# Records as the stationary operand in two 64-column halves of the array, in a kernel that sorts edges while it sums them

## The diff under test

The placing matmuls swap their operands: the records, padded with zeros from 50 to 64 columns, are stationary, and `slot_hot` (128 columns) moves. Even columns of edges go to the left 64 columns of the array and their sums to partitions 0 to 63, odd ones to the right 64 and to partitions 64 to 127. ScalarE copies the three parts' halves (128x384) to SBUF, and one matmul for each part (three a sort) with the copy as stationary operand and a constant `fold` (two identity matrices stacked) moving, adds the halves and turns them back to slots by rows. The last three ninths stand in other units than before, and the decoding on VectorE one unit earlier. The sums stand in other places of the same PSUM bank.

```diff
--- before.py
+++ after.py
@@ -68,6 +68,7 @@
     PIECE = 4
     NINTHS = EDGES // PIECE
     SHARED = EDGES * BLK // 2
+    HALF = P // 2
     U_SCALE = 2 * W
     assert CHUNKS <= P and (CH - 1) * LANES < BLK and BQ % PIECE == 0
 
@@ -164,6 +165,8 @@
         minus_lane = take(1)
         plus_one = take(1)
         nwin_i, nwide_i = (take(NG, 1).bitcast(I32) for _ in range(2))
+        fold = take(HALF)
+        folded = take(PART * P).rearrange("p (a s) -> p a s", a=PART)
 
         take = carve(temps)
         quadT = take(QR)
@@ -195,7 +198,8 @@
         hsn, hsT, gb, sess, selrow = (take(P) for _ in range(5))
         hs_part, sess_part = (take(2 * D).rearrange("p (k d) -> p k d", k=2) for _ in range(2))
         take = carve(small)
-        recs = take(2 * PIECE * 2 * CH).rearrange("p (k c x h) -> p k c x h", k=2, c=PIECE, x=2)
+        recs_all = take(2 * PIECE * HALF)
+        recs = recs_all.rearrange("p (k c s) -> p k c s", k=2, c=PIECE)
         chunk_hot = take(EDGES * CH // 2).bitcast(F16).rearrange("p (e h) -> p e h", h=CH)
         take = carve(small)
         erow = take(QR).rearrange("p (b d) -> p b d", d=D)
@@ -258,8 +262,9 @@
         bcol_ps = pm
         order_ps = pt[1][:, 0:PART * BLK].rearrange("p (a b) -> p a b", b=BLK)
         place_ps = pt[1][:, 0:P]
-        slots_ps = pt[1][:, PART * BLK:PART * BLK + 2 * CHUNKS].rearrange("p (a x h) -> p a x h", a=PART, x=2)
-        bad_ps = pt[1][:, PART * BLK + 2 * CHUNKS:PART * (BLK + 1) + 2 * CHUNKS]
+        halves_ps = pt[1][:, 0:PART * P].rearrange("p (a s) -> p a s", a=PART)
+        slots_ps = pt[1][:, P:P + 2 * CHUNKS].rearrange("p (a x h) -> p a x h", a=PART, x=2)
+        bad_ps = pt[1][:, PART * P:PART * P + PART]
         first_bc = pt[0][:, 0:NG]
 
         beta_banks = (win[2], pm)
@@ -286,6 +291,8 @@
         order_done = sem("order_done")
         bad_done = sem("bad_done")
         ninth_done = sem("ninth_done")
+        halves_copied = sem("halves_copied")
+        slots_done = sem("slots_done")
         place_done = sem("place_done")
         sorted_groups = sem("sorted_groups")
         bcol_spread = sem("bcol_spread")
@@ -425,9 +432,9 @@
         SORT_EARLY = {"columns": 19, "hot": (20, None, None), "pairs": None, "codes": None, "ranks": (None, None, None),
                       "slots": None, "ninths": {}, "decode": None}
         SORT = {"columns": None, "hot": (None, 1, 2), "order": 4, "pairs": 4, "codes": 5, "ranks": (6, 8, 9), "slots": 10, "bad": 16,
-                "ninths": {11: (0, 1), 12: (2, 3), 13: (4, 5), 15: (6,), 16: (7, 8)}, "decode": 18, "place": 19}
+                "ninths": {11: (0, 1), 12: (2, 3), 13: (4, 5), 14: (6, 7), 15: (8,)}, "copy": 15, "fold": 16, "decode": 17, "place": 19}
         SORT_ALONE = {"columns": 0, "hot": (0, 0, 0), "order": 0, "pairs": 0, "codes": 0, "ranks": (1, 1, 1), "slots": 1, "bad": 4,
-                      "ninths": {2: (0, 1, 2), 3: (3, 4, 5), 4: (6, 7, 8)}, "decode": 4, "place": 5}
+                      "ninths": {2: (0, 1, 2), 3: (3, 4, 5), 4: (6, 7, 8)}, "copy": 4, "fold": 4, "decode": 4, "place": 5}
 
         steppers = {}
 
@@ -763,9 +770,15 @@
                     a, part = e * PIECE // BQ, e * PIECE % BQ
                     pe.wait_ge(sort_step, sort_at(n, S_RANK + 2 * (e + 1)))
                     for c in range(PIECE):
-                        last = mm(slots_ps[:, a, :, :], slot_hot[:, e % 2, c, :], recs[:, e % 2, c, :, :],
-                                  start=part + c == 0, stop=part + c == BQ - 1)
+                        half = c % 2 * HALF
+                        last = mm(halves_ps[half:half + HALF, a, :], recs[:, e % 2, c, :], slot_hot[:, e % 2, c, :],
+                                  start=part + c < 2, stop=part + c >= BQ - 2, tile_position=(0, half))
                     last.then_inc(ninth_done, 1)
+                if when["fold"] == m:
+                    pe.wait_ge(halves_copied, n + 1)
+                    for a in range(PART):
+                        last = mm(slots_ps[:, a, :, :], folded[:, a, :], fold[:, 0:2 * CH], start=True, stop=True)
+                    last.then_inc(slots_done, 1)
                 if when["bad"] == m:
                     pe.wait_ge(sort_step, sort_at(n, S_RANK))
                     mm(bad_ps, every, bad16, start=True, stop=True).then_inc(bad_done, 1)
@@ -1050,6 +1063,12 @@
                 else:
                     copy_rows(layer, i, u)
 
+            def copy_halves(n):
+                act.wait_ge(ninth_done, n * NINTHS + NINTHS)
+                if n:
+                    act.wait_ge(slots_done, n)
+                nc.scalar.copy(folded, halves_ps).then_inc(halves_copied, 1)
+
             def norms(src, squares, which, n, squared, at, root):
                 for b in range(n):
                     last = nc.scalar.activation(squares(b), src(b), ACT.Square, accum_out=ss[:, which, b:b + 1])
@@ -1114,6 +1133,8 @@
                 for m in range(ALONE):
                     j, ahead = (m + SETS) % SETS, m + SETS
                     columns(j, used(layer, j) + ahead // SETS, ahead * Q if ahead < ALONE else direct_col(0, ahead - ALONE))
+                    if layer == 0 and SORT_ALONE["copy"] == m:
+                        copy_halves(0)
                 distances(layer, 0, 0)
                 one_hots(layer, 0, 0)
 
@@ -1130,6 +1151,8 @@
                         columns(TAIL_SET, direct_use(layer, i, ahead), REST_COL)
                     for u in units_of(m):
                         unit(layer, i, u, final)
+                        if layer == 0 and not final and SORT["copy"] == u:
+                            copy_halves(i + 1)
                         if not first:
                             quad_steps(ready, layer, i, u)
 
@@ -1266,6 +1289,8 @@
                 mark(v.memset(place_f, 0.0))
                 mark(v.memset(every, 1.0))
                 mark(v.memset(plus_one, 1.0))
+                mark(v.memset(recs_all, 0.0))
+                mark(v.tensor_tensor(fold, ident[:, 0:HALF], ident[:, HALF:P], ALU.add))
                 mark(v.memset(all_ok[:, :], 1.0))
                 mark(v.tensor_copy(pick16, ident[:, :]))
                 link(v.tensor_tensor(lane_of, ident[:, :], iota[:, 0:P], ALU.mult))
@@ -1421,11 +1446,11 @@
                     dve.wait_ge(sort_step, sort_at(n, S_RANK))
                 v.tensor_tensor(slot_hot[:, k, :, :], iota.unsqueeze(1).broadcast_to([P, PIECE, P]),
                                 eslot[:, es].unsqueeze(2).broadcast_to([P, PIECE, P]), ALU.is_equal).then_inc(sort_step, 1)
-                v.tensor_tensor(recs[:, k, :, :, :], chunk_hot[:, es, :].unsqueeze(2).broadcast_to([P, PIECE, 2, CH]),
+                v.tensor_tensor(recs[:, k, :, 0:2 * CH].rearrange("p c (x h) -> p c x h", x=2), chunk_hot[:, es, :].unsqueeze(2).broadcast_to([P, PIECE, 2, CH]),
                                 ecv[:, es, :].unsqueeze(3).broadcast_to([P, PIECE, 2, CH]), ALU.mult).then_inc(sort_step, 1)
 
             def sort_decode(n):
-                dve.wait_ge(ninth_done, n * NINTHS + NINTHS)
+                dve.wait_ge(slots_done, n + 1)
                 dve.wait_ge(bad_done, n + 1)
                 v.tensor_scalar(okb, bad_ps, 0.0, None, ALU.is_equal).then_inc(sort_step, 1)
                 v.tensor_scalar(badb, bad_ps, 0.0, None, ALU.is_gt).then_inc(sort_step, 1)
```

## The computation

```python
N, D, B, L, NNZ, LAYERS = 12500, 128, 1024, 50, 200000, 2

def spmm(h):
    return jax.ops.segment_sum(adj_val[:, None] * h[adj_col], adj_row, num_segments=N)
h = E
acc = E
for _ in range(LAYERS):
    h = _l2norm(spmm(h))
    acc = acc + h
graph_item_embs = acc / (LAYERS + 1)
hidden = graph_item_embs[items]
# ... attention over the 50 items of each session gives sess_emb
select = W_K * _l2norm(sess_emb)
scores = select @ _l2norm(graph_item_embs).T
```

## The kernel as it stood

| | before |
|---|---|
| median of 3 runs | 3074.27 us (3071.09 to 3077.01) |
| the profiled execution: own time / span | 3077.62 us / 3075.8 us |
| busy over the span: PE, PEld, DVE, ACT, POOL | 2643.0, 2239.5, 2156.4, 1645.5, 2083.2 us |
| busy from 200 to 1200 us (layer 0, 13 periods): PE, PEld, DVE, ACT, POOL | 921.12, 810.54, 819.95, 529.63, 702.13 us |
| mean granted TensorE clock: whole span / 200 to 1200 us | 0.91 / 0.94 |
| the placing matmuls (L766), all from 56 to 1381 us | 1296 PE records, 195.7 us busy |

### One profiled run, no edit

How to read it: one execution, slowest core, us unless ns; L and a number is a source line. 1 busy time by engine, 2 the same in 40 slices (tenths; PEclk the granted TensorE clock), 3 DMA queues, 4 the chain that set the end, 5 groups by cost and what they waited for, 6 DMA issues and landing times.

```text
span 3075.8 us, 99261 instructions
## 1 busy us (share of the span) xinstructions
PE 2643.0 (86%) x36527; PEld 2239.5 (73%) x36528; DVE 2156.4 (70%) x7090; ACT 1645.5 (53%) x3593; POOL 2083.2 (68%) x2040
## 2 busy tenths in 40 slices
PE   4899999999999999998599999999999999716677
PEld 3778888888888888887378887888887888614344
DVE  5788888888788788885357777777776676515555
ACT  1355555555555555556057666666676666513444
POOL 6777776777677676774677777777776777277630
PEclk8899999999899999999599999999999999856778
DMA  7421111112111111111522222222222222188994
GB/s 137 67 55 47 47 47 49 47 47 51 45 47 50 46 48 48 48 48 41 143 54 78 72 65 75 68 72 73 65 74 63 72 74 64 53 89 95 157 151 187
DMA packets 201720, 219.81 MB, mean 71 GB/s; under 512 B 103896, under 2 KB 155186, under 8 KB 201234
## 3 DMA queue, kind: packets, MB, share of 16 engines
q0 software_dynamic: 68224, 146.21, 24.0%
q1 hardware_dynamic: 133010, 67.11, 7.9%
HBM read 168.30 MB, written 44.87 MB: 69 GB/s over the span
## 4 chain that ended last, share of the span: by engine, by line
PE 52%; DVE 15%; POOL 10%; issue 9%; ACT 9%; DMA 3%; DVEq 1%; SPq 0%; ACTq 0%; POOLq 0%
PE py L728 17%; PE win L707 9%; PE win L740 8%; POOL arena L625 7%; PE pt L766 6%; PE py L740 5%; DVE stages L1358 5%; ACT arena L1038 4%; POOL gnat L625 3%; DVE arena L1336 2%; PE pm L717 2%; ACT stages L1032 2%; DVE temps L1400 2%; DMA gnat<-gm_scratch,cidx 2%; ACT temps L1055 1%
## 5 line engine op out<-in xcount | busy, mean ns | idle before, releaser
L625 POOL DMA_INDIRECT arena<-in_L_rec_E,idx_ring x916 | 1007.2, 1100 | 422.2 <-issue 259.7
L1358 DVE TENSOR_SCALAR stages<-arena,stages 128x128 f32<-128x128 f32 x2700 | 769.5, 365 | 499.7 <-PE win L740 292.2
L625 POOL DMA_INDIRECT arena<-h_scratch,idx_ring x916 | 883.0, 964 | 329.7 <-issue 308.6
L728 PE MATMUL py<-gnat,arena 128*32 128x128 f32 x21600 | 767.7, 281 | 88.8 <-ACT arena L1038 76.3
L728 PEld LDWEIGHTS py<-gnat,arena 128*32 128x32 f32 x21600 | 557.5, 111 | 192.6 <-ACT arena L1038 132.8
L1025 ACT ACTIVATE arena<-pm,stages 128x512 f16<-128x512 f32 (+1 forms) x756 | 484.3, 641 | 285.0 <-PE pm L717 250.9
L740 PE MATMUL win<-stages 128*128 128x128 f32 x3600 | 545.3, 293 | 47.9 <-DVE stages L1358 46.9
L1032 ACT COPY stages<-py 128x512 f32<-128x512 f32 (+1 forms) x756 | 407.5, 539 | 295.5 <-PE py L728 228.4
L740 PEld LDWEIGHTS win<-stages 128*128 128x128 f32 x3600 | 449.2, 194 | 153.3 <-issue 129.7
L1336 DVE TENSOR_SCALAR arena<-arena 128x128 f32<-128x128 f32 x1840 | 497.2, 363 | 74.5 <-PE win L707 46.9
L1038 ACT ACTIVATE arena<-arena,stages 128x512 f32<-128x512 f16 (+1 forms) x756 | 513.3, 679 | 0.1
(11 more groups left out here) (213 smaller groups left out, 2215.1 us busy)
## 6 DMA issues: line engine op xcount, KB each, us to landing
scores<-stages SPq DMA_DIRECT2D x24, 768.0 KB, 21.5
arena<-in_L_rec_E,idx_ring POOLq DMA_INDIRECT x916
arena<-h_scratch,idx_ring POOLq DMA_INDIRECT x916
gm_scratch<-temps SPq DMA_DIRECT2D x48, 256.0 KB
h_scratch<-temps SPq DMA_DIRECT2D x24, 256.0 KB, 2.4
small<-in_L_rec_E SPq DMA_DIRECT2D x24, 256.0 KB
scores<-arena SPq DMA_DIRECT2D x8, 768.0 KB, 4.2
arena<-gm_scratch,cidx POOLq DMA_INDIRECT x100, 15.7
```

The costliest lines, as they stand in the source:

```text
L625: nc.gpsimd.indirect_dma_start(dst, None, src, bass.IndirectOffsetOnAxis(ap=index, axis=0)).then_inc(s, 16)
L728: last = mm(brow_ps[at, c * D:(c + 1) * D], oh[:, c * P + j * TILE:c * P + (j + 1) * TILE], gnat_b[:, min(b % CH * LANES + j, BLK - 1), :] ...
L1358: v.tensor_scalar(bsel[:, u % 2, c, :], iota, brow[:, at], bval[:, at], ALU.is_equal, ALU.mult).then_inc(bsel_ready, 1)
```

## On the chip

New time over old: 0.9769, so faster.

The changed kernel takes 3003.87 us (median of 4 runs, 3002.9 to 3004.7) against 3075.44 us before (median of 4 runs, one more than on the page before): ratio 0.9769, 95% interval 0.9754 to 0.9785.

The account below looks back on a forecast made before the run. TensorE was taken to hold the chain for some two thirds of a period, VectorE the rest; 4.9 us saved less 1.3 added left 3.6 us a period, cut to 2.0 at 55%: 36 us, so 3038 us, range 3012 to 3066.

Parts of the forecast that it names:

- two halves work side by side: Placing matmuls in layer 0: two halves side by side bring 72 records through in 6.0 us, 4.9 us less a period.
- The price of a record: Placing matmuls on TensorE: about 68 ns a record with two halves side by side, against 136 ns on the whole array.
- The first pair of a period: Placing matmuls after a stretch of waiting: 1.1 us more for the slow first pair, within the 6.0 us.
- The best case of 3.6 us a period: Layer 0 sorts: 4.9 us less for placing matmuls, about 1.3 us added by fold and ScalarE copy, leaving 3.6 us.
- The slack of GpSimd: GpSimd's gathers take 881 us of 1000 and wait 120 us for ScalarE, so allow a period about 9 us shorter.
- only some 55% of the saving would reach the time: Layer 0 periods: VectorE holds the chain for a third, so 2.0 us of 3.6 us a period counts, 36 us in all.

## Afterwards

### Why the prediction was wrong in size and right in direction

Forecast were 3038 us, 36 us less than before; measured were 3003.87 us, 71.6 us less.

**The main cause is the one forecast: two halves work side by side, and TensorE's sort takes less time on the path.** With all placing matmuls (those that multiply the slots' one-hots with the records) sent to one half, and everything else of the change kept, the kernel took 3060.6 us, ratio 1.0004 to the kernel before in the same timing (3061.7 us); with two halves the ratio is 0.978. At full clock 16 records of the placing matmuls take 1.72 us in the old form, 1.89 us with the operands swapped in one half, and 1.02 us in two halves (the granted clock is 1.00 over each). So the two steps stand apart: the swap costs 10% a record, the second half gives 1.85 times.

**The price of a record: right.** The prediction took 68 ns a record from half of a 136 ns matmul; it is 64 ns. The first pair of a period, at half clock, was put at 1.1 us above full clock; it is 1.0 us above (2.00 against 1.02). In busy time a sort's placing matmuls came out as forecast: 10.9 us before, 5.9 us after (83.2 us over 14), where 6.0 us was said.

**The best case of 3.6 us a period: right by luck.** It was 4.9 us saved less 1.3 us added, and both terms are some 0.7 us too high. The saving was taken from mean busy times; on the chain of waits it is 4.25 us (9.90 to 5.65). In the kernel before, the placing matmuls of the period from 641.6 us on are busy for 10.40 us, 0.5 us more than on the chain (a pair at full clock is busy for 1.89 us and has 1.72 us of the chain), and the mean of 10.9 us also holds the second pairs that ran at half clock (3.29 us on the chain). Of the addition, the fold was put at 0.8 us and takes 0.60 us on the chain. The rest was half a microsecond for the ScalarE copy, which doesn't appear on the chain at all.

**The slack of GpSimd: counted too large.** The prediction let a period shrink by about 9 us before the gathers set the pace, since GpSimd waited 120 us in 1000 for indices. But the gathers grew dearer as the periods grew shorter: one with its gap takes 1.38 us before, 1.45 us after and 1.48 us in the changed kernel with the filling. With the change and with TensorE's waits filled by matmuls of no use (told below), GpSimd had no wait left (0.6 us in 1000) in periods of 70 to 72 us, only some 4 us shorter than the 75 of before. The change alone still left it 23 us of waits in 1000.

**The failed step: that only some 55% of the saving would reach the time.** The prediction worked out 3.6 us a period at best and cut it to 2.0, because VectorE is busy 82% and holds the chain for a third of the period. But the two engines' parts of the period follow each other. VectorE's part measures 27.1 us before and after, so none of the saving is lost to it. In the rest TensorE sets the pace, and what it is spared there shortens the period, nearly all of it: on the chain the placing matmuls fell from 9.90 to 5.65 us, the fold added 0.60, which makes 3.65 us, and that part fell from 47.9 to 44.4 us. The old kernel's chain did pass through VectorE once in this part (selections and two operations of the ninth, 685.26 to 687.32 us), but TensorE stood idle for next to nothing of that, as its own instructions in order of time show (kernel before: start us, us, engine, line, what):

```profile
685.05 0.33 PE L717 MATMUL pm<-bcol,stages 128*128 128x128 f16 x3
685.35 1.08 PE L728 MATMUL py<-gnat,arena 128*32 128x128 f32 x32
686.36 0.94 PE L740 MATMUL py<-stages 128*128 128x128 f32 x6
687.36 1.09 PE L766 MATMUL pt<-small,temps 128*128 128x50 f32 x8
```

The shortest periods fell from about 75.0 to 71.4 us; 17 times 3.6 us is 61 us, where the prediction had 36.

**Left out: the clock.** The 17 periods lost 76.4 us, so about 15 us is more than the shortest periods explain. It lies in the longer periods of the old kernel, 78 us and more. Behind the first two periods there are four of them, and in all four the granted clock stayed at half for 13 to 17 us (14, 17, 13.5 and 14 us, from 514, 818, 1050 and 1203.5 us on), where a period of 75.0 us has it there for 6 to 7 us. Two of the four stretches (kernel before; us, then busy us of PE, PEld, DVE, ACT, POOL, then the granted clock):

```profile
514.50:526.50 12.00, 11.71 (x81) 10.94 (x81) 7.03 (x19) 1.89 (x3) 6.76 (x6) 0.50 0.14 34
819.00:835.00 16.00, 15.75 (x123) 14.36 (x123) 10.06 (x31) 3.57 (x6) 6.70 (x6) 0.50 0.09 26
```

In the first of these the low clock also caught the second pair, as the chain of waits shows (510 to 560 us, kernel before):

```profile
514.79 3.66 PE pt L766 x16
...
522.32 3.29 PE pt L766 x16
...
529.39 1.72 PE pt L766 x16
```

The changed kernel has no such period after the first, and its low stretches there last at most about 7 us. Two things do away with them. The new places of the steps do so alone: with nothing else changed, the kernel before became 0.45% faster (ratio 0.9955), and its four longer periods were gone. So do the two halves with the steps in their old places: the changed kernel with the old places has ratio 0.9776, against 0.9779 with the new ones. The two gains don't add up. Why the low clock ends sooner in either was not tested.

**How much of the gain is clock.** In the kernel before TensorE waits 2.7 and 1.3 us for VectorE ahead of the first pair, and after that the granted clock is at half (0.50 over the pair's 3.65 us, 0.57 on average over 8 us around it). In the changed kernel it falls one wait earlier: the eight records between the waits run at half clock too, 2.05 us at 0.50 instead of 1.13 us at 1.00. TensorE's instructions in order of time, first of the kernel before, then of the changed one (in brackets the wait ahead):

```profile
666.35 1.13 PE L740 MATMUL win<-stages 128*128 128x128 f32 x8 [2.66 <-DVE stages L1358]
668.74 3.65 PE L766 MATMUL pt<-small,temps 128*128 128x50 f32 x16 [1.26 <-DVE small L1424]
```

```profile
639.10 2.05 PE L747 MATMUL win<-stages 128*128 128x128 f32 x8 [2.64 <-DVE stages L1383]
641.49 2.00 PE L774 MATMUL pt<-temps,small 128*64 128x128 f32 x16 [0.34 <-DVE small L1449]
```

So part of the low stretch now falls where VectorE leads, and VectorE's part is no longer for it. Filling the waits of the old kernel with matmuls of no use kept the clock at full (1.00 from 200 to 1200 us) and gave it 68.6 us (ratio 0.9774), as much as the change itself. Of the 3.65 us that a period is spared, 1.65 us comes from the first pair, whose records ran at half clock and were dear for it. An estimate from the chains, with every pair at its price at full clock, gives 7.97 us before (four times 1.72, and 1.09) and 4.67 us after (four times 1.02, and 0.59); less 0.60 for the fold that saves 2.7 us a period, 46 us of the 76.4. By this estimate the other 30 us are the clock: the dear first pair and the longer periods. The change and the filling take partly the same time away: together they give a ratio of 0.9683, not the 0.956 of the product. Filled, the changed kernel is 27.5 us below the filled old one, not the 46 us of the estimate, and there GpSimd limits: its gathers run without a break. So the 27.5 us is only a lower bound of what the shorter records give at full clock, and the 46 us stays an estimate.

### What to carry to other kernels

Where two engines lead in turn within a period, price a saving by the part in which its engine leads: there it counted nearly in full here (3.5 of 3.65 us a period), and the other engine's busy share, an average over both parts, is no reason for a discount. Look at the granted clock just behind each wait of TensorE; at half clock (0.50) 16 records took 3.65 us that take 1.72 at full (1.00), and ten matmuls of no use in the waits of a period were worth as much here (68.6 us) as the restructured operation. When a saving is large, see which engine has little slack left: here GpSimd's wait for indices went from 120 us in 1000 to 23, and to 0.6 with the clock full. Its slack is less than its waits, since each gather with its gap grew from 1.38 to 1.48 us as they came closer together.

### What the runs showed of the hardware

- fp32 matmuls with 64 stationary and 128 moving columns take 118 ns a record in one half of the array (16 records in 1.89 us, the kernel with one half) and 64 ns in two halves in turn (16 in 1.02 us, the changed kernel), both at a granted clock of 1.00. In the changed kernel both halves write the same tile `pt` (L774), on partitions 0 to 63 and 64 to 127.
- With 128 stationary and 50 moving columns an fp32 record takes 108 ns (16 in 1.72 us, L766 of the kernel before), not much less than the 136 ns with 128 moving columns (8 in 1.09 us, L740), both at 1.00.
- One fp32 matmul shows as two records: 14 sorts of 36 placing matmuls are the 1008 records of L774 in the changed kernel. There weight loads overlap matmuls: from 200 to 1200 us they are busy for 793.6 us and the matmuls for 928.4 us of the 1000.
- In the kernel before, half clock (0.50) lasted 6 to 7 us in the shortest periods and 13 to 17 us in four longer ones; those periods took 78 to 80 us instead of 75.
- In 13 of the 17 periods of the kernel before the granted clock was at full behind a first wait of TensorE of 2.6 to 2.7 us (1.00, in one of them 0.97) and at half (0.50) behind a second of 1.3 us, with 1.1 us of matmuls between them; in 15 of the 17 of the changed kernel it was at half (0.50) behind the first of them, 2.6 to 2.7 us, already. With the waits filled it stayed at full (1.00 from 200 to 1200 us), and the kernel before took 2.3% less.
